# A GpSimd power for the inverse root of the variances, and loops written out, in a four-layer convolution tower

## The chip, the cores and the metric

The kernel runs on one core of one Trainium2 chip. The metric is the device time of one execution in microseconds (us); the time given is the median of several runs. The profile is one execution, recorded by the hardware profiler.

## The reference, cut to what matters

The input is 64 clips of 10240 samples. Each clip goes through four strided 1-D convolutions with 128 channels. After each of them every time step is normalised over its channels and passed through a relu:

```python
def _cnorm(x, g, b):
    m = jnp.mean(x, axis=1, keepdims=True)
    v = jnp.var(x, axis=1, keepdims=True, ddof=1)
    return (x - m) * jax.lax.rsqrt(v + EPS) * g[None, :, None] + b[None, :, None]

h = relu(_cnorm(_conv(x, conv0_w, conv0_b, 5, 3), n0_w, n0_b))      # 64 x 128 x 2048
h = relu(_cnorm(_conv(h, conv1_w, conv1_b, 4, 2), n1_w, n1_b))      # 64 x 128 x 512
h = relu(_cnorm(_conv(h, conv2_w, conv2_b, 2, 1), n2_w, n2_b))      # 64 x 128 x 256
h = relu(_cnorm(_conv(h, conv3_w, conv3_b, 2, 1), n3_w, n3_b))      # 64 x 128 x 128
```

A three-layer perceptron (128 to 512 to 512 to 1, with gelu) gives each of the 128 time steps an importance, by which they are pooled to 64. Attention within groups of clips' tokens and a routed two-layer feed-forward part follow; the change does not touch them.

## The kernel before, in words

The channels lie on the 128 partitions, the time steps on the free axis. Each engine has its own program, and the programs meet only at semaphores, which count up through the whole kernel. There are four stages: a statistics stage (to about 133 us) that prepares the first layer's normalised patches, the convolution rounds (about 134 to 836 us), the perceptron (to 1083 us) and the pooling, attention and expert part (to the end).

**Convolution rounds.** Clips go in 16 groups of four, and `step(g, par)` is one round; there are 19 (g = 0 to 18), since the layers of a group are spread over rounds. In round g TensorE runs, in this order: `conv1` for clip 0 of group g (24 matmuls of 128x512); `variances`, which sums the squares of the seven tiles that round g-1 made into one PSUM bank, V; `conv1` for the clips 1, 2 and 3; `conv3` for group g-2; and two tiles of `conv2` for group g-1. Matmuls of `conv0` for the next clip and the seven broadcasts `bcast` of the inverse roots are put between them as fills. Rounds 16, 17 and 18 have no `conv1`: they drain the pipeline.

**One clip's hand-offs.** A `conv0` result goes to ScalarE (`relu0`, L456), from there to VectorE (`low0`, L629), four times for a clip. Then GpSimd copies four border columns (`borders0`, L383), and only then may `conv1` of that clip start (its wait for `h0_pads`).

**The inverse roots of a round.** VectorE takes V to `vs` = variance + EPS (L674, 128x512). It then makes the reciprocal in four parts of 128 columns (L683), put between its four `low0` of clip 2. ScalarE takes the square root of all four (L507) behind its `centre` of clip 1, giving `rs`. VectorE splits `rs` into three bf16 parts with four operations (L688 to L699), the first of them behind the first `low0` of clip 3; the result `RS` feeds the broadcasts. `normalise` (L639), a relu on ScalarE (L488), `split` (L658, L660) and GpSimd's `borders` (L392, L393) follow for each tile.

**Loops.** `each_iteration` issues the rounds 0 to 2 and 15 to 18 one after another, and the rounds 3 to 14 in a hardware loop of six turns with two rounds each. In it the counts that waits compare with are computed in registers. `mlp_steps` does the same for the 16 steps of the perceptron: 0, 1 and 12 to 15 written out, 2 to 11 in a loop of five turns. The sync engine's loop over its loads of R is of its own and stays.

Of the kernel before, what the change touches and what calls it, by code (L numbers as in the profile page):

```python
# [9 lines left out]
ALU = mybir.AluOpType  # L10
ACT = mybir.ActivationFunctionType
AX = mybir.AxisListType

P = 128
# [75 lines left out]
def until(eng, sem, count):  # L90

    if isinstance(count, int) and count <= 0:
        return
    eng.wait_ge(sem, count)
# [9 lines left out]

def each_iteration(eng, step, before_last=None):

    for g in range(LOOP_FROM):
        step(g, g % 2)
    with eng.Fori(0, (LOOP_TO - LOOP_FROM) // 2) as i:
        for d in range(2):  # L110
            step(i * 2 + (LOOP_FROM + d), (LOOP_FROM + d) % 2)
    for g in range(LOOP_TO, LAST + 1):
        if g == LAST and before_last:
            before_last()
        step(g, g % 2)
# [32 lines left out]
def has(g, what):  # L148

    if not isinstance(g, int):  # L150
        return True
    return {"conv1": g < NG, "conv2": 0 <= g - 1 < NG, "conv3": 0 <= g - 2 < NG, "next": g + 1 < NG,
            "batch": 0 <= g - 1 and g <= LAST}[what]
# [33 lines left out]
def convolutions(nc, a, outer, bank, F, cols, ident, mlp_weights):  # L187
# [3 lines left out]
    with ExitStack() as ctx:  # L191
# [165 lines left out]
        @block.gpsimd  # L357
        def _(pool):


            pool.wait_ge(x_in, 16)
            W = STEP_T * STR0

            def stage(i):
                for d in range(2):
                    waits_behind(pool, x_in, 16, (turned, i * 2 + (d - 1)))
                    nc.gpsimd.tensor_copy(xst[:, d, 0:W + 5], xs[:, bass.ds(i * (2 * W) + d * W, W + 5)]).then_inc(staged, 1)

            def low(c, k):

                m = c * NTAP + k
                pool.wait_ge(mid_ready, m + 1)
                nc.gpsimd.tensor_tensor(S[:, m % SR, 2, :], rt[:, m % 2, :], S[:, m % SR, 1, :], ALU.subtract)\
                    .then_inc(low_ready, 1)

            statistics(pool, stage, lambda c: None, low, 2)

            def borders0(clip, slot):

                waits_behind(pool, x_in, 16, (h0_low, clip * 4 + 4), (conv1_done, clip - 1))  # L380
                t = A0[:, slot]
                for (r, c), (r1, c1) in (((2, 0), (2, 1)), ((3, 0), (1, 1)), ((0, T1 + 1), (2, T1)), ((1, T1 + 1), (1, T1))):
                    nc.gpsimd.tensor_copy(t[:, :, r, c:c + 1], t[:, :, r1, c1:c1 + 1].bitcast(F32))\  # L383
                        .then_inc(h0_pads, 1)

            def borders(g, n, tile):
                level, s = tile
                if level == 3:
                    return
                waits_behind(pool, x_in, 16, (al_done, splits_before(g) + n + 1))  # L390
                buf, w, c = (A1, T2, slice(s, s + 1)) if level == 1 else (A2, T3, slice(2 * s, 2 * s + 2))
                nc.gpsimd.tensor_copy(buf[:, :, 1, c, 0:1], buf[:, :, 1, c, 1:2].bitcast(F32)).then_inc(a_pads, 1)  # L392
                nc.gpsimd.tensor_copy(buf[:, :, 0, c, w + 1:w + 2], buf[:, :, 0, c, w:w + 1].bitcast(F32))\  # L393
                    .then_inc(a_pads, 1)

            borders0(0, 0)

            def step(g, par):
                norms = tiles_of(g, norm_tiles, FULLN)
                if has(g, "conv1"):  # L400
                    for s in range(3):
                        borders0(g * 4 + (s + 1), (s + 1) % 2)
                for n in range(len(norms)):
                    borders(g, n, norms[n])
                if has(g, "next"):
                    borders0(g * 4 + 4, 0)

            each_iteration(pool, step)

        @block.scalar  # L410
        def _(act):
# [83 lines left out]
            def step(g, par):  # L495
                tiles = tiles_of(g, conv_tiles, FULL)
                norms = tiles_of(g, norm_tiles, FULLN)
                conv1 = has(g, "conv1")
                if conv1:
                    for s in range(2):  # L500
                        for r in range(4):
                            relu0(g * 4 + (s + 1), (s + 1) % 2, r)
                        centre(g, par, s, tiles[s])
                if has(g, "batch"):
                    act.wait_ge(iv_done, g * 4)
                    until(act, parts_done, g * 4 - 6)
                    nc.scalar.activation(rs[:, :], iv[:, :], ACT.Sqrt).then_inc(rs_done, 1)  # L507
                if conv1:
                    for r in range(4):
                        relu0(g * 4 + 3, 1, r)  # L510
                    centre(g, par, 2, tiles[2])
                relus = [lambda n=n: relu(g, par, n, norms[n]) for n in range(len(norms))]
                centres = [lambda n=n: centre(g, par, n, tiles[n]) for n in range(3 if conv1 else 0, len(tiles))]
                ahead = [lambda r=r: relu0(g * 4 + 4, 0, r) for r in range(4)] if conv1 and has(g, "next") else []
                if conv1:
                    order = relus[:4] + centres[:1] + ahead[:1] + relus[4:5] + ahead[1:2] + relus[5:6] + centres[1:2] \
                        + relus[6:] + ahead[2:] + centres[2:]
                else:
                    order = relus + centres
                for work in order:  # L520
                    work()
# [4 lines left out]
        def _(dve):  # L526
# [138 lines left out]
            def step(g, par):  # L665
                norms = tiles_of(g, norm_tiles, FULLN)
                conv1 = has(g, "conv1")
                batch = has(g, "batch")
                if conv1:
                    for r in range(4):  # L670
                        low0(g * 4 + 1, 1, r)
                if batch:
                    dve.wait_ge(var_done, g)
                    nc.vector.tensor_scalar(vs[:, :], V[:, :], 1.0 / (P - 1), EPS, ALU.mult, ALU.add)\  # L674
                        .then_inc(vs_done, 1)
                for part, r in ((0, 0), (1, 1), (None, 2), (2, 3), (3, None)):
                    if conv1 and r is not None:
                        low0(g * 4 + 2, 0, r)
                    if batch and part is not None:
                        if part == 0:  # L680
                            dve.wait_ge(vs_done, g)
                        c = slice(part * P, (part + 1) * P)
                        nc.vector.reciprocal(iv[:, c], vs[:, c]).then_inc(iv_done, 1)  # L683
                if conv1:
                    low0(g * 4 + 3, 1, 0)
                if batch:
                    dve.wait_ge(rs_done, g)
                    nc.vector.tensor_copy(mt[:, :], rs[:, :]).then_inc(parts_done, 1)  # L688
                    dve.wait_ge(parts_done, g * 4 - 3)
                    nc.vector.scalar_tensor_tensor(rr[:, :], mt[:, :], minus[:, 0:1], rs[:, :], ALU.mult, ALU.add)\  # L690
                        .then_inc(parts_done, 1)
                if conv1:
                    low0(g * 4 + 3, 1, 1)
                if batch:
                    dve.wait_ge(parts_done, g * 4 - 2)
                    nc.vector.tensor_copy(mt[:, :], rr[:, :]).then_inc(parts_done, 1)
                    dve.wait_ge(parts_done, g * 4 - 1)
                    until(dve, spread, norms_before(g))
                    nc.vector.scalar_tensor_tensor(RS[:, :], mt[:, :], minus[:, 1:2], rr[:, :], ALU.mult, ALU.add)\  # L699
                        .then_inc(parts_done, 1)  # L700
                if conv1:
                    low0(g * 4 + 3, 1, 2)
                    low0(g * 4 + 3, 1, 3)

                for n in range(9):
                    if n < len(norms):
                        normalise(g, par, n, norms[n])
                    if 0 <= n - 2 < len(norms):
                        split(g, par, n - 2, norms[n - 2])
                    if n >= 5 and conv1 and has(g, "next"):  # L710
                        low0(g * 4 + 4, 0, n - 5)
# [203 lines left out]

def mlp_steps(eng, step):

    step(0, 0)
    step(1, 1)
    with eng.Fori(1, NG // 2 - 2) as i:  # L920
        for d in range(2):
            step(i * 2 + d, d)
    for i in range(NG - 4, NG):
        step(i, i % 2)


# [866 lines left out]
```

## Time and profile before

| | |
|---|---|
| median of three runs | 1342.48 us (1341.9 to 1343.13) |
| the profiled execution | 1341.94 us, its span 1340.0 us |
| busy: TensorE / VectorE / ScalarE / GpSimd | 84% / 60% / 50% / 15% |
| rounds with a `conv1` and a set of inverse roots | g = 1 to 15, 15 rounds |
| rounds with a set of inverse roots and no `conv1` | g = 16 to 18, 3 rounds |

The profile is read by time rather than by total, since the stages have different limits. In a timeline row the number in brackets is the idle time of the engine just before the row, with the instruction that ended it. PE is TensorE, DVE VectorE, ACT ScalarE, POOL GpSimd.

### The profile page before, as it was taken

The page shows a single profiled execution, that of the slowest core. Times are in us where ns is not written, and L with a number is a line of the kernel's source. Part 1 is how long each engine was busy: PE and PEld are TensorE (multiplying, and loading weights), DVE is VectorE, ACT ScalarE, POOL GpSimd, SP SyncE. Part 2 cuts the span into 40 slices and gives each one's busy share as a digit, 9 for nine tenths or more (in the row PEclk, how much of TensorE's full clock was granted, in tenths as well). Part 3 has the DMA queues.
Part 4 walks back from the last instruction along what each step waited for, and adds up shares of the span by engine and source line. Part 5 has one row for each costly group of instructions (what it writes and reads, how often), then busy time and mean ns, then how long its engine had stood idle before and what let it go on. Part 6 is the DMA issues. An engine that isn't in the chain of part 4 may idle for free. (4 is left out here: it accounts for less than half of the span.)

```text
span 1340.0 us, 18903 instructions
## 1 busy us (share of the span) xinstructions
PE 1120.9 (84%) x5178; PEld 806.9 (60%) x5178; DVE 804.6 (60%) x1828; ACT 663.5 (50%) x1317; POOL 195.5 (15%) x618
## 2 busy tenths in 40 slices
PE   4560889999999999999999963899999956688876
PEld 3550556666666666666666631677777745577675
DVE  7996355667766667766667656443333438855840
ACT  1443345566556566555666542333443425465563
POOL 1344000111000111000111000000000346431000
PEclk9555889999999999999999975899999977687696
DMA  3234211111111111111111100000000020111212
GB/s 139 65 94 127 80 54 40 42 52 41 40 53 40 40 50 41 40 53 40 40 49 30 40 0 2 1 1 0 0 2 0 1 81 1 56 44 43 72 48 56
DMA packets 57392, 56.86 MB, mean 42 GB/s; under 512 B 15126, under 2 KB 49410, under 8 KB 56834
## 3 DMA queue, kind: packets, MB, share of 16 engines
q1 hardware_dynamic: 56514, 56.11, 13.8%
q8 instruction: 20, 0.33, 0.1%
q10 hardware_dynamic: 832, 0.20, 0.1%
q14 instruction: 26, 0.21, 0.1%
HBM read 36.16 MB, written 11.53 MB: 36 GB/s over the span
## 5 line engine op out<-in xcount | busy, mean ns | idle before, releaser
L784 PE MATMUL bank<-A,wc 128*128 128x512 f32 x1536 | 440.8, 433 | 19.2 <-POOL A L383 19.2
L784 PEld LDWEIGHTS bank<-A,wc 128*128 128x128 f32 x1536 | 295.7, 193 | 97.5 <-issue 22.7
L629 DVE SCALAR_TENSOR_TENSOR A<-bank,A 128x512 fp32r<-128x512 f32 x256 | 171.8, 682 | 160.2 <-ACT A L456 159.9
L456 ACT ACTIVATE A<-bank 128x512 fp32r<-128x512 f32 x256 | 151.4, 599 | 134.8 <-PE bank L770 129.5
L1158 PE MATMUL bank<-Z,W 128*128 128x512 f32 x768 | 182.0, 393 | 4.3 <-issue 4.3
L804 PE MATMUL bank<-A,wc 128*128 128x512 f32 x576 | 165.1, 434 | 5.6 <-POOL A L393 5.5
L1158 PEld LDWEIGHTS bank<-Z,W 128*128 128x128 f32 x768 | 145.5, 190 | 36.5 <-issue 4.7
L1084 ACT ACTIVATE Z<-bank,cols 128x512 f32<-128x512 f32 x128 | 87.5, 690 | 149.0 <-PE bank L1158 148.7
L467 ACT ACTIVATE Y<-bank,bc 128x512 f32<-128x512 f32 x112 | 77.0, 688 | 134.8 <-PE bank L784 90.6
L770 PE MATMUL bank<-R,W 108*128 108x512 bf16 x256 | 101.7, 399 | 37.3 <-DMA R<-scratch 32.5
L804 PEld LDWEIGHTS bank<-A,wc 128*128 128x128 f32 x576 | 111.3, 195 | 32.6 <-POOL A L393 11.9
L1119 DVE CAST Z<-Z 128x512 fp32r<-128x512 f32 x64 | 28.4, 444 | 134.9 <-ACT Z L1084 134.9
L639 DVE TENSOR_TENSOR N<-bank,Y 128x512 f32<-128x512 f32 x112 | 76.9, 688 | 34.1 <-PE bank L842 33.9
L488 ACT ACTIVATE AF<-N,cols 128x512 f32<-128x512 f32 x96 | 81.4, 854 | 31.4 <-DVE N L639 31.1
L383 POOL CAST A<-A 128x2 fp32r<-128x2 f32 x256 | 36.0, 189 | 406.2 <-DVE A L629 319.3
L770 PEld LDWEIGHTS bank<-R,W 108*128 108x128 bf16 x256 | 24.9, 98 | 106.0 <-issue 81.2
L469 ACT ACTIVATE sq<-bank,bc 128x512 f32<-128x512 f32 x112 | 76.4, 682 | 0.0
L747 PE MATMUL bank<-TG,XT 86*128 86x176 f32 x128 | 42.9, 487 | 31.5 <-DVE var L592 31.5
L660 DVE TENSOR_TENSOR A<-AF,A 128x512 fp32r<-128x512 f32 x96 | 66.6, 693 | 3.3
L842 PE MATMUL bank<-RS,selB 128*128 128x512 bf16 x112 | 45.7, 412 | 25.1 <-DVE RS L699 22.1
L683 DVE RECIPROCAL iv<-vs 128x128 f32<-128x128 f32 x72 | 64.7, 927 | 0.1
L997 POOL TENSOR_TENSOR cs_less_n<-csT,iota 128x520 f32<-128x520 f32 x16 | 21.8, 1362 | 242.3 <-ACT csT L988 242.3
(161 smaller groups left out, 1400.9 us busy)
## 6 DMA issues: line engine op xcount, KB each, us to landing
R<-scratch SPq DMA_DIRECT2D x192, 144.0 KB
scratch<-S SPq DMA_DIRECT2D x44, 192.0 KB, 2.1
GW<-wx SPq DMA_DIRECT2D x128, 64.5 KB, 1.9
xs<-in_xpad SPq DMA_DIRECT2D x1, 2562.5 KB, 11.3
wx<-in_wr SPq DMA_DIRECT2D x1, 2064.0 KB
out<-O SPq DMA_DIRECT2D x16, 128.0 KB, 2.0
wraw<-in_wconv SPq DMA_DIRECT2D x1, 1024.0 KB, 5.4
R<-in_mlp SPq DMA_DIRECT2D x1, 1024.0 KB, 5.2
```

The costliest lines, as they stand in the source:

```text
L456: nc.scalar.activation(A0[:, slot, 0, r, 1:T1 + 1], P0[r % 2][:, :], ACT.Relu).then_inc(h0_high, 1)
L467: nc.scalar.activation(Y[:, par, row_of(tile), :], src[:, :], ACT.Identity, bias=bias)
L469: nc.scalar.activation(sq[:, square_of(tile, par), :], src[:, :], ACT.Square, bias=bias).then_inc(y_done, 1)
L488: nc.scalar.activation(dst, src, ACT.Relu, scale=cols[:, CG + level - 1:CG + level], bias=cols[:, CN + level - 1:CN + level]).then_inc(rel ...
L629: nc.vector.scalar_tensor_tensor(A0[:, slot, 1, r, 1:T1 + 1], P0[r % 2][:, :], 0.0, A0[:, slot, 0, r, 1:T1 + 1].bitcast(F32), ALU.max, ALU ...
L639: nc.vector.tensor_tensor(N[:, slot, :], RB[norms_par(g, par, n)][:, :], Y[:, 1 - par, row_of(tile), :], ALU.mult)\
L660: nc.vector.tensor_tensor(lo, src, hi.bitcast(F32), ALU.subtract).then_inc(al_done, 1)
L770: nc.tensor.matmul(P0[r % 2][:, :], W0[:, :], R[0:K0ROWS, slot, :].rearrange("p (e r q) -> p r e q", e=2 * CHUNKS, r=4)[:, r], start=True, ...
L784: mm = nc.tensor.matmul(CONV[s % 2][:, :], wc[:, w, tap, :], A0[:, s % 2, x, r, o:o + T1], start=(n == 0), stop=(n == 23))
L804: mm = nc.tensor.matmul(dst[:, :], wc[:, wp, first + tap, :], buf[:, x, psi, cl, o:o + w], start=(n == 0), stop=(n == 11))
L1084: nc.scalar.activation(dst, bank[at][:, :], ACT.Gelu, bias=cols[:, b:b + 1]).then_inc(z_gelu, 1)
L1158: mm = nc.tensor.matmul(bank[at][:, :], lhs, rhs, start=(k == 0), stop=(k == 3 * depth - 1))
```

## The change

Three things are changed. All rounds and all perceptron steps are written out, with no hardware loop, so that the counts of their waits are constants. VectorE's four reciprocals and ScalarE's square root of each round are removed. In their place GpSimd computes `rs` as `vs` to the power of `iv`, where `iv` is now a 128x512 tensor filled once with -0.5. The power stands in GpSimd's program between the borders of clip 1 and those of clip 2, and it waits for `vs` of its round.

```diff
 def each_iteration(eng, step, before_last=None):
-    for g in range(LOOP_FROM):
-        step(g, g % 2)
-    with eng.Fori(0, (LOOP_TO - LOOP_FROM) // 2) as i:
-        for d in range(2):
-            step(i * 2 + (LOOP_FROM + d), (LOOP_FROM + d) % 2)
-    for g in range(LOOP_TO, LAST + 1):
+    for g in range(LAST + 1):
         if g == LAST and before_last:
             before_last()
         step(g, g % 2)
...
+            nc.gpsimd.memset(iv[:, :], -0.5).then_inc(iv_done, 1)
             borders0(0, 0)
             def step(g, par):
                 norms = tiles_of(g, norm_tiles, FULLN)
                 if has(g, "conv1"):
-                    for s in range(3):
+                    borders0(g * 4 + 1, 1)
+                if has(g, "batch"):
+                    until(pool, parts_done, g * 4 - 6)
+                    pool.wait_ge(iv_done, 1)
+                    pool.wait_ge(vs_done, g)
+                    nc.gpsimd.tensor_tensor(rs[:, :], vs[:, :], iv[:, :], ALU.pow).then_inc(rs_done, 1)
+                if has(g, "conv1"):
+                    for s in range(1, 3):
                         borders0(g * 4 + (s + 1), (s + 1) % 2)
...
-                if has(g, "batch"):
-                    act.wait_ge(iv_done, g * 4)
-                    until(act, parts_done, g * 4 - 6)
-                    nc.scalar.activation(rs[:, :], iv[:, :], ACT.Sqrt).then_inc(rs_done, 1)
...
                     if batch and part is not None:
-                        if part == 0:
-                            dve.wait_ge(vs_done, g)
-                        c = slice(part * P, (part + 1) * P)
-                        nc.vector.reciprocal(iv[:, c], vs[:, c]).then_inc(iv_done, 1)
+                        pass
...
 def mlp_steps(eng, step):
-    step(0, 0)
-    step(1, 1)
-    with eng.Fori(1, NG // 2 - 2) as i:
-        for d in range(2):
-            step(i * 2 + d, d)
-    for i in range(NG - 4, NG):
+    for i in range(NG):
         step(i, i % 2)
```

## Rows read from the trace of the kernel before

**Rows 1.** The page: the span, and TensorE's busy time.

```profile
span 1340.0 us, 18903 instructions
PE 1120.9 (84%) x5178; PEld 806.9 (60%) x5178; DVE 804.6 (60%) x1828; ACT 663.5 (50%) x1317; POOL 195.5 (15%) x618
```

**Rows 2.** Busy time by stretch: rounds 1 to 14, and the draining rounds.

```profile
188.45:736.37 547.92, 530.96 (x2287) 348.93 (x2285) 368.36 (x598) 325.44 (x515) 56.92 (x384) 1.00 0.15 44
...
775.50:836.50 61.00, 25.30 (x82) 13.27 (x81) 36.76 (x59) 18.30 (x25) 2.71 (x16) 0.66 0.00 0
```

**Rows 3.** TensorE's waits, 188 to 736 us: us in total, times, longest.

```profile
PE bank L784 <- POOL A L383: 13.5, 29, 1.0
PE bank L804 <- POOL A L393: 2.1, 12, 0.2
```

**Rows 4.** Timeline of round 9 (in the loop), up to clip 2's conv1.

```profile
503.18 0.50 PE L784 MATMUL bank<-A,wc 128*128 128x512 f32 x1
503.31 0.69 DVE L674 TENSOR_SCALAR vs<-bank 128x512 f32<-128x512 f32 x1 [2.41 <-PE bank L831]
508.16 0.60 ACT L456 ACTIVATE A<-bank 128x512 fp32r<-128x512 f32 x1 [0.81 <-PE bank L770]
508.79 0.69 DVE L629 SCALAR_TENSOR_TENSOR A<-bank,A 128x512 fp32r<-128x512 f32 x1 [0.71 <-ACT A L456]
509.60 0.56 POOL L383 CAST A<-A 128x2 fp32r<-128x2 f32 x4 [8.02 <-DVE A L629]
510.30 0.49 PE L784 MATMUL bank<-A,wc 128*128 128x512 f32 x1 [0.34 <-POOL A L383]
```

**Rows 5.** The same round, up to clip 3's conv1.

```profile
511.27 0.63 ACT L507 ACTIVATE rs<-iv 128x512 f32<-128x512 f32 x1
511.80 1.24 ACT L456 ACTIVATE A<-bank 128x512 fp32r<-128x512 f32 x2
...
515.98 1.28 DVE L629 SCALAR_TENSOR_TENSOR A<-bank,A 128x512 fp32r<-128x512 f32 x2
...
518.08 0.50 PE L784 MATMUL bank<-A,wc 128*128 128x512 f32 x1 [0.58 <-POOL A L383]
```

**Rows 6.** TensorE's timeline in round 2, which is written out.

```profile
222.20 0.50 PE L784 MATMUL bank<-A,wc 128*128 128x512 f32 x1
...
229.24 0.49 PE L784 MATMUL bank<-A,wc 128*128 128x512 f32 x1 [0.26 <-POOL A L383]
...
236.83 0.50 PE L784 MATMUL bank<-A,wc 128*128 128x512 f32 x1 [0.50 <-POOL A L383]
```

**Rows 7.** Busy time: perceptron step 1 (written out), step 4 (loop).

```profile
861.28:876.08 14.80, 14.80 (x69) 11.29 (x68) 5.33 (x10) 5.88 (x9) 0.00 (x0) 1.00 0.00 1
905.68:920.48 14.80, 14.80 (x69) 11.29 (x68) 5.34 (x10) 5.79 (x9) 0.00 (x0) 1.00 0.00 0
```

**Rows 8.** Timeline of round 16, the first that drains.

```profile
778.84 0.69 DVE L674 TENSOR_SCALAR vs<-bank 128x512 f32<-128x512 f32 x1 [6.92 <-PE bank L831]
779.56 3.39 DVE L683 RECIPROCAL iv<-vs 128x128 f32<-128x128 f32 x4
782.98 0.63 ACT L507 ACTIVATE rs<-iv 128x512 f32<-128x512 f32 x1 [6.17 <-DVE iv L683]
783.64 0.43 DVE L688 CAST mt<-rs 128x512 bf16<-128x512 f32 x1 [0.69 <-ACT rs L507]
...
786.16 1.03 PE L842 MATMUL bank<-RS,selB 128*128 128x512 bf16 x2 [7.38 <-DVE RS L699]
```

**Rows 9.** Groups by line, VectorE and GpSimd: count, then busy and mean ns.

```profile
L683 DVE RECIPROCAL iv<-vs 128x128 f32<-128x128 f32 x72 | 64.7, 927 | 0.1
...
L1003 POOL TENSOR_TENSOR steps_between<-above 128x512 f32<-128x512 f32 x16 | 16.9, 1057 | 1.3
```

**Rows 10.** Busy time and granted clock: after two 2.1 us waits, and around a 4.3 us wait.

```profile
170.79:177.61 6.82, 4.55 (x11) 2.58 (x11) 2.38 (x4) 1.80 (x3) 0.56 (x4) 0.50 0.22 65
...
843.20:850.00 6.80, 4.64 (x11) 3.70 (x12) 1.99 (x4) 0.00 (x0) 0.00 (x0) 0.50 0.00 0
```

## The prediction

> **What bounds the kernel now.** I read the page first: the span is 1340.0 us and TensorE is busy for 84% of it [rows 1]. Then I cut the span into stages. In a row of such a cut stand the stretch's length, the busy time of TensorE, of its weight loads, of VectorE, ScalarE and GpSimd, and behind these the granted clock as a share of 2.4 GHz. From 188 to 736 us TensorE is busy 531.0 of 547.9 us at a clock of 1.00, while GpSimd is busy 56.9 [rows 2]. So the steady rounds are bound by TensorE, and whatever leaves VectorE or ScalarE there pays only where TensorE waits. The draining rounds differ: TensorE is busy 25.3 of 61.0 us [rows 2]. The list of waits then says what TensorE waits for in the steady rounds: 13.5 us, 29 times, for GpSimd's border copies of `conv1`, and 2.1 us, 12 times, for those of `conv2` [rows 3]. That second wait comes 12 times, as many as there are rounds in the loop. The timeline of one round last shows how much room each hand-off has, and this is what the forecast hangs on.
>
> **The loops.** The same work stands in the trace in both forms, so this part needs no assumption. `conv1` of clip 1 takes from 503.18 to 510.30, 7.12 us, in a round of the loop [rows 4] and from 222.20 to 229.24, 7.04 us, in one that is written out [rows 6]: 0.08. `conv1` of clip 2 takes from 510.30 to 518.08, 7.78 us, in the loop [rows 4, 5] and from 229.24 to 236.83, 7.59 us, outside: 0.19 [rows 6]. The wait at `conv2` is 2.1/12 = 0.17 us a round [rows 3]; I take all of it as the loop's. Together 0.44 us, times 12 rounds: 5.3 us gained. It can't be much more, since all waits of 188 to 736 us sum to 17 us [rows 2]; at least the first two terms, 3.2 us, should show. In the perceptron the gain is nothing: a step takes 14.80 us with TensorE busy for all of it, in the loop and outside [rows 7].
>
> The Trainium skill (Runtime: NRT & Kernel Launch, Instruction fetch mechanics) says that a taken branch can break the sequential prefetch of instructions and stall the engine. By that rule the perceptron's five turns would cost something; the two equal steps show that here they don't, so by the trace this rule adds nothing to the 5.3 us.
>
> **What leaves ScalarE and VectorE.** The reciprocals are hidden in steady rounds: the last `low0` before the border copy starts at 508.79 because it waited 0.71 us for ScalarE, not because a reciprocal was ahead of it [rows 4]. What covers them is the four-step chain of fills, and that stays. The square root does matter a little. It runs at 511.27, and the first two `relu0` of clip 3 come right behind it at 511.80 [rows 5]; without it the first could start about 0.5 us earlier. At the end of that chain VectorE runs the last two `low0` back to back from 515.98 to 517.26, GpSimd copies the borders, and TensorE waits 0.58 us [rows 5], 0.50 us outside the loop [rows 6]. Moving the start of the chain up by 0.5 us takes back between nothing and 0.50 us of it. I take 0.30, since the split of `rs` between the `low0` moves up only as far as each `conv0` lets it. In 15 rounds that is 4.5 us (0 to 7.5).
>
> **What the power costs.** It starts when `vs` is there: 503.31 + 0.69 = 504.00, about 504.1 with the hand-off. Behind it in GpSimd's queue stand the borders of clip 2, which now begin at 509.60 and which TensorE awaits [rows 4]. So the power has 509.6 - 504.1 = 5.5 us of cover. Each us beyond it moves the start of clip 2's `conv1` by a us, and everything behind it, in 15 rounds. VectorE's own wait for `rs` then doesn't add: its `low0` of clip 3 moves with `conv1`, and comes after the borders that come after the power. Call the duration X. Steady rounds cost 15 x max(0, X - 5.5).
>
> In the three draining rounds nothing covers it. From the end of `vs` (779.53) to the first use of `rs` (783.64) pass 4.1 us, in which the reciprocals take 3.39 and the root 0.63 [rows 8]. TensorE waits 7.38 us for the end of this chain [rows 8]. The power with its hand-offs (0.1) takes their place: 3 x (X - 4.0), a gain if it is short.
>
> **How long the power takes.** No row shows one. From below: GpSimd's plain two-input operation of the same shape, 1.06 us [rows 9]. From above I go by iterative functions. VectorE's reciprocal takes 3.39 us for 512 columns back to back [rows 8], against 0.69 for a plain operation on it [rows 4]: 4.9 times, or 5.4 times by the mean of 0.927 for 128 columns [rows 9]. At the same ratio one such function would take GpSimd 5.2 to 5.7 us. A power of a tensor by a tensor needs at least two, a logarithm and an exponential, so 10.4 to 11.4. Code that overlaps the two, element by element, would lie between one and two. The plain subtraction is near in shape and far in arithmetic, the reciprocal the other way round; I go by the arithmetic and take the middle, X = 8.0 us, and keep 1.06 and 11.4 as the ends.
>
> The Trainium skill (GPSIMD Engine Reference, Performance versus the Vector engine) has GpSimd about twice as slow as VectorE on a two-input operation; the rows here have 1.06 against 0.69, 1.5 times. An estimate by the page, two times the reciprocal's 3.39 to 3.7, would be some 7 us, and the sum below would be near 1364 in place of 1382.
>
> **The sum.** From the profiled execution's own 1341.94 us, whose span is 1340.0: - 5.3 (loops) - 4.5 (ScalarE) + 15 x 2.5 = 37.5 (clip 2's `conv1` late) + 3 x 4.0 = 12.0 (draining rounds) = 1381.6. The median of the runs lies 0.5 above the profiled one, so 1382. In general T = 1332.1 + 3(X - 4.0) + 15 max(0, X - 5.5). It crosses the time before at X = 5.8 us.
>
> **Rivals.**
>
> *The power fits (the other side).* If X is at most 5.5 us, no steady round feels it, the loops' and ScalarE's gains stay, and the draining rounds change by 3(X - 4.0). That is 1337 at 5.5, 1332 at 4.0, 1323 at 1.06. For it speaks that GpSimd runs plain operations within 1.5 times of VectorE, and that 8.02 us of its time before the borders are idle [rows 4]. Against it speaks what a reciprocal costs. It decides at X = 5.8, one place: the start of clip 2's borders.
>
> *The power is very long and the clock falls too.* At X = 11.4 the wait in each round is 6 us and the sum 1443. After two waits of 2.1 us TensorE was granted 0.50, that is 1.2 GHz, for 6.8 us, and likewise around a wait of 4.3 us [rows 10]; the waits for the borders, up to 1.0 us long, left it at 1.00 from 188 us on [rows 2, 3]. A stretch of 6.8 us at half speed costs 3.4 us; in 15 rounds 51, so 1494 at X = 11.4 and more above it. At my 8.0 the wait is about 2.8 us once a round, and I count no loss of clock.
>
> *The two parts cancel.* X between 5.6 and 6.0 gives 1340 to 1345.
>
> *The written-out program is starved of instructions.* The written-out rounds and steps in the trace run no slower than those in the loop [rows 6, 7], so I give it little. Half a us for each of 22 rounds and steps that were in loops would turn the 5.3 us gained into 6 lost, 1393 in all.
>
> **How the numbers follow.** Forecast, X from 6.0 to 11.4 without a loss of clock: 0.39, own range 1345 to 1443. Very long: 0.15. Fits: 0.38. Cancels: 0.06. Starved: 0.02, on the slow side. The fitting case is nearly as likely, and only the unmeasured X separates them. The range goes from 1325 (X = 1.6, little is below that) to 1495 (the long case's beginning), and leaves out about 0.17. Slower by over 0.2%: 0.39 + 0.15 + 0.02 = 0.56. Faster by over 0.2%: 0.38. Within 0.2%, about what a measurement of this kernel tells from no change: 0.06.
>
> **What would show it.** Right: power rows on GpSimd of some 8 us; in the steady rounds TensorE's wait before clip 2's `conv1` grown from 0.34 to about 2.8 us with GpSimd as its releaser, the borders of clip 2 directly behind the power, and each round longer by some 1.8 us (2.5 less 0.44 and 0.30). The wait before clip 3's `conv1` should shrink from 0.58 to 0.3 or less, and the wait at `conv2` vanish. In round 16 `rs` should come X + 0.1 after `vs`, and TensorE wait about 11.4 us. The perceptron's steps should stay at 14.80 us. Wrong: GpSimd's power under 5.5 us, a clock below 1.00 in the rounds, or VectorE standing at its wait for `rs` while clip 3's first `low0` is long done, which would mean a later place decides.

## The result: the time more than doubles

The changed kernel takes 2746.5 us (median of 4 runs), against 1342.2 beside it: 2.047 times as long, 95% interval 2.044 to 2.050. The profiled execution took 2746.2 with a span of 2744.3. The forecast was 1382 with a range to 1495: the side was right, the size wrong by far.

The page has the cause in one group. These are its lines on the busy times, on the granted clock, on the power, on two of TensorE's groups and on VectorE's first use of `rs` (busy us, mean ns of one, idle time before them).

```profile
PE 1151.6 (42%) x5161; PEld 828.9 (30%) x5178; DVE 750.7 (27%) x1756; ACT 652.1 (24%) x1299; POOL 1673.8 (61%) x637
...
PEclk7585766757577575766757576675655559997777
...
L402 POOL TENSOR_TENSOR rs<-vs,iv 128x512 f32<-128x512 f32 x18 | 1478.8, 82158 | 62.3 <-DVE vs L673 62.3
L780 PE MATMUL bank<-A,wc 128*128 128x512 f32 x1536 | 470.8, 457 | 1160.4 <-POOL A L378 1160.4
...
L800 PE MATMUL bank<-A,wc 128*128 128x512 f32 x576 | 165.9, 436 | 5.5 <-POOL A L388 5.5
...
L684 DVE CAST mt<-rs 128x512 bf16<-128x512 f32 x18 | 7.5, 418 | 247.0 <-POOL rs L402 247.0
```

One power of 128x512 takes 82.16 us, where 8.0 was assumed and 11.4 was the upper end. GpSimd went from 195.5 busy us [rows 1] to 1673.8, and TensorE's idle time before `conv1` grew to 1160 us, which GpSimd's border copies end.

Round 9 in the timeline answers to [rows 4]. `vs` comes at the same point, and everything then follows the power.

```profile
1127.33 0.69 DVE L673 TENSOR_SCALAR vs<-bank 128x512 f32<-128x512 f32 x1 [2.41 <-PE bank L827]
...
1128.19 82.16 POOL L402 TENSOR_TENSOR rs<-vs,iv 128x512 f32<-128x512 f32 x1 [2.59 <-DVE vs L673]
...
1210.31 0.55 POOL L378 CAST A<-A 128x2 fp32r<-128x2 f32 x4
1210.91 0.80 PE L780 MATMUL bank<-A,wc 128*128 128x512 f32 x1 [76.94 <-POOL A L378]
...
1212.83 0.69 DVE L628 SCALAR_TENSOR_TENSOR A<-bank,A 128x512 fp32r<-128x512 f32 x1 [79.33 <-ACT A L459]
1213.44 0.42 DVE L684 CAST mt<-rs 128x512 bf16<-128x512 f32 x1
```

The borders of clip 2 stand right behind the power, and `conv1` of clip 2 starts 0.6 us after they begin: 76.94 us of waiting in place of the 0.34 of [rows 4]. VectorE never waits for `rs` here: `mt` follows `low0` of clip 3 at once. That holds in every steady round: the 247.0 us of the page's last line are three waits of some 82.3 us, those of the draining rounds. The order of events is the one forecast; the length isn't, nor, as shown below, the clock.

In round 16, which answers to [rows 8], nothing covers the power.

```profile
1949.69 0.69 DVE L673 TENSOR_SCALAR vs<-bank 128x512 f32<-128x512 f32 x1 [6.91 <-PE bank L827]
1950.56 82.14 POOL L402 TENSOR_TENSOR rs<-vs,iv 128x512 f32<-128x512 f32 x1 [7.33 <-DVE vs L673]
...
2035.65 0.63 PE L838 MATMUL bank<-RS,selB 128*128 128x512 bf16 x1 [86.01 <-DVE RS L695]
```

TensorE waits 86.0 us there, against 7.38 [rows 8]; some of it is a matmul record that is missing ahead of the row. In rounds 17 and 18 the same wait is 85.6.

The last view of this kernel is busy time by stretch in round 9 (length; busy TensorE, weight loads, VectorE, ScalarE, GpSimd; granted clock): during the power, around the restart of `conv1`, and the rest of the round. The fourth row, which answers to [rows 7], is a step of the perceptron that was in the loop before.

```profile
1137.90:1209.50 71.60, 0.00 (x0) 0.00 (x0) 0.00 (x0) 0.00 (x0) 71.60 (x1) 0.50 0.00 0
1209.50:1216.40 6.90, 5.49 (x14) 3.65 (x15) 2.76 (x5) 1.20 (x2) 1.36 (x5) 0.53 0.01 2
1216.40:1237.53 21.13, 20.97 (x89) 14.26 (x89) 15.30 (x27) 13.88 (x22) 3.00 (x20) 1.00 0.14 42
...
2297.76:2312.56 14.80, 14.80 (x70) 11.29 (x69) 5.33 (x10) 5.87 (x10) 0.00 (x0) 1.00 0.00 1
```

While TensorE waits, its clock is at 0.50 (1.2 GHz), and it stays there after `conv1` has begun again, for 5.1 us in round 9 and for 3.0 to 6.3 us in the 15 rounds. So clip 2's `conv1` is also slow: from start to start it took 8.40 to 9.89 us, 137.5 in 15 rounds, where 15 written-out ones of before would take 7.59 each. The formula of the prediction gives 1332.1 + 3 x 78.16 + 15 x 76.66 = 2716.5 at X = 82.16. The profile is 29.7 above it. Clip 2's `conv1` gives 28.1 of that (137.5 less 15 x 7.29, the 7.59 with the 0.30 taken off that the sum had assumed), and the wait at `conv2`, which didn't go, 2.0 (L800 above); the small rest has the other sign. The 28.1 are a net figure: the same `conv1` takes 7.03 us at full clock without its later wait (run 5 below), so the clock costs 137.5 - 15 x 7.03 = 32 us, and the sum had taken 4 us too little off for ScalarE's root.

### The profile page after: what moved, and what is told of

The parts are those of the page before. It is cut to its first block and busy times, and to the rows that moved or that the text cites. A ratio compares the mean times of both kernels' runs of the same rounds, so it can differ in the third digit from the quotient of the medians.

```text
span 2744.3 us, 17286 instructions
## 1 busy us (share of the span) xinstructions
PE 1151.6 (42%) x5161; PEld 828.9 (30%) x5178; DVE 750.7 (27%) x1756; ACT 652.1 (24%) x1299; POOL 1673.8 (61%) x637
## 5 line engine op out<-in xcount | busy, mean ns | idle before, releaser
L402 POOL TENSOR_TENSOR rs<-vs,iv 128x512 f32<-128x512 f32 x18 | 1478.8, 82158 | 62.3 <-DVE vs L673 62.3
L780 PE MATMUL bank<-A,wc 128*128 128x512 f32 x1536 | 470.8, 457 | 1160.4 <-POOL A L378 1160.4
L780 PEld LDWEIGHTS bank<-A,wc 128*128 128x128 f32 x1536 | 315.9, 206 | 1243.7 <-POOL A L378 1176.5
L800 PE MATMUL bank<-A,wc 128*128 128x512 f32 x576 | 165.9, 436 | 5.5 <-POOL A L388 5.5
L838 PE MATMUL bank<-RS,selB 128*128 128x512 bf16 x95 | 39.0, 411 | 260.6 <-DVE RS L695 257.2
L387 POOL CAST A<-A 128x2 fp32r<-128x2 f32 (+1 forms) x96 | 18.5, 193 | 193.8 <-DVE A L659 193.8
L766 PE MATMUL bank<-R,W 108*128 108x512 bf16 x256 | 108.7, 427 | 37.3 <-DMA R<-scratch 32.4
L800 PEld LDWEIGHTS bank<-A,wc 128*128 128x128 f32 x576 | 111.7, 196 | 33.0 <-POOL A L388 12.0
L838 PEld LDWEIGHTS bank<-RS,selB 128*128 128x128 bf16 x112 | 10.7, 97 | 292.0 <-DVE RS L695 259.5
L684 DVE CAST mt<-rs 128x512 bf16<-128x512 f32 x18 | 7.5, 418 | 247.0 <-POOL rs L402 247.0
```

Of the source, the lines that this page charges most:

```text
L402: nc.gpsimd.tensor_tensor(rs[:, :], vs[:, :], iv[:, :], ALU.pow).then_inc(rs_done, 1)
L766: nc.tensor.matmul(P0[r % 2][:, :], W0[:, :], R[0:K0ROWS, slot, :].rearrange("p (e r q) -> p r e q", e=2 * CHUNKS, r=4)[:, r], start=True, ...
L780: mm = nc.tensor.matmul(CONV[s % 2][:, :], wc[:, w, tap, :], A0[:, s % 2, x, r, o:o + T1], start=(n == 0), stop=(n == 23))
L800: mm = nc.tensor.matmul(dst[:, :], wc[:, wp, first + tap, :], buf[:, x, psi, cl, o:o + w], start=(n == 0), stop=(n == 11))
```

## The experiments

All times are medians, and each ratio is to the kernel before, run on the same chip beside it.

**1. Only the loops written out.** Both loop bodies become plain loops of the generator, as in the change; VectorE and ScalarE keep their work.

```diff
-    with eng.Fori(0, (LOOP_TO - LOOP_FROM) // 2) as i:
...
+    for g in range(LAST + 1):
...
-    with eng.Fori(1, NG // 2 - 2) as i:
...
+    for i in range(NG):
```

> Only the loops are written out; reciprocals on VectorE and the root on ScalarE stay. The prediction's step says 5.3 us less than before, 1337: 0.08 + 0.19 + 0.17 us in each of 12 rounds. The rival: the 0.17 us at conv2 isn't the loop's, since in the changed kernel, written out as it is, TensorE still waits 5.5 us for the borders of L388; then only 0.27 x 12 = 3.2 us go, 1339. A second rival, that the longer program itself costs part of the 28 us by which the changed kernel is over the sum with the measured power, would give 1342 plus up to 28. The perceptron's steps stay at 14.80 us in each case.

Measured: 1338.4 us, ratio 0.997 (0.996 to 0.998), so 4.2 us less (2.7 to 5.5). TensorE's waits from 190 to 733 us (us in total, times, longest) answer to [rows 3], and the starts of the last three `conv1` of round 9 to [rows 4] and [rows 5]:

```profile
PE bank L779 <- POOL A L378: 11.9, 29, 1.0
PE bank L799 <- POOL A L388: 2.1, 12, 0.2
```

```profile
502.07 0.50 PE L779 MATMUL bank<-A,wc 128*128 128x512 f32 x1
...
509.11 0.49 PE L779 MATMUL bank<-A,wc 128*128 128x512 f32 x1 [0.26 <-POOL A L378]
...
516.70 0.49 PE L779 MATMUL bank<-A,wc 128*128 128x512 f32 x1 [0.52 <-POOL A L378]
```

Clip 1's `conv1` now takes 7.04 us and clip 2's 7.59, as in the rounds that were always written out; the 12 waits at `conv2` are all still there. So 0.27 us a round is the loop's, not 0.44. By the trace the rounds give 12 x 0.27 = 3.2 us; the interval holds both this and the 5.3 forecast, and it is the wait that tells them apart.

**2. The power, with the loops kept.** The other half of the change alone. The edit is against the changed kernel, and the perceptron gets its loop back in the same way.

```diff
+    with eng.Fori(0, (LOOP_TO - LOOP_FROM) // 2) as i:
+        for d in range(2):
+            step(i * 2 + (LOOP_FROM + d), (LOOP_FROM + d) % 2)
...
```

> The power in place of reciprocal and root, with both hardware loops kept. If the power alone makes the change slow, this is 3 to 5 us above the changed kernel, about 2750. If the written-out program has a part in the 28 us that the sum with X = 82.16 leaves over (2716.5 against 2746.5), it is up to 28 us below it, about 2720.

Measured: 2749.7 us, ratio 2.048 (2.044 to 2.051), within the interval of the full change. The longer program has no part in the 29.7 us.

**3. The power by its size.** Seven operations on tensors of their own, in GpSimd's idle time in the perceptron stage.

```diff
+            nc.gpsimd.tensor_tensor(tr[:, 0:1], tx[:, 0:1], te[:, 0:1], pw)
+            nc.gpsimd.tensor_tensor(tr[:, 16:32], tx[:, 16:32], te[:, 16:32], pw)
+            nc.gpsimd.tensor_tensor(tr[:, 64:128], tx[:, 64:128], te[:, 64:128], pw)
+            nc.gpsimd.tensor_tensor(tr[0:32, 128:192], tx[0:32, 128:192], te[0:32, 128:192], pw)
+            nc.gpsimd.tensor_tensor(tr[:, 192:256], tb[:, 192:256], te[:, 192:256], pw)
+            nc.gpsimd.tensor_tensor(tr[:, 256:320], tx[:, 256:320], te[:, 256:320], ALU.mult)
+            nc.gpsimd.tensor_tensor(tr[:, 320:384], tx[:, 320:384], th[:, 320:384], pw)
```

> The kernel before, with seven more GpSimd operations on tensors of their own, in the perceptron's stage where GpSimd is idle; the output is unaffected. Powers with exponent -0.5 of 1, 16 and 64 columns by 128 partitions; 64 columns by 32 partitions; 64 columns of a base of 1234.5 in place of 1.7; a multiply of 64 columns; 64 columns with exponent 2. If the cost goes by the column, 64 columns take 82.16 x 64/512 = 10.3 us, 16 columns 2.6 and 1 column under 0.4, the 32 partitions change nothing, and the multiply takes about 0.2 to 0.3. If a fixed cost of each instruction (or of its first use) is a part, one column takes several us. If base or exponent decide, the last power or that of 1234.5 differs by more than a tenth. The time stays at that of before, within 0.2%, since some 45 us of powers fit into the 242 us that GpSimd waits there.

Measured: 1344.6 us in the one run. GpSimd's timeline (start, duration), in the order of the diff:

```profile
839.14 1.34 POOL L1072 TENSOR_TENSOR trial<-trial 128x1 f32<-128x1 f32 x1 [20.25 <-DMA iota<-in_iota]
839.72 3.50 POOL L1073 TENSOR_TENSOR trial<-trial 128x16 f32<-128x16 f32 x1
843.19 11.06 POOL L1074 TENSOR_TENSOR trial<-trial 128x64 f32<-128x64 f32 x1
854.22 10.79 POOL L1075 TENSOR_TENSOR trial<-trial 32x64 f32<-32x64 f32 x1
864.99 10.71 POOL L1076 TENSOR_TENSOR trial<-trial 128x64 f32<-128x64 f32 x1
875.50 0.31 POOL L1077 TENSOR_TENSOR trial<-trial 128x64 f32<-128x64 f32 x1
875.78 10.98 POOL L1078 TENSOR_TENSOR trial<-trial 128x64 f32<-128x64 f32 x1
```

By the distance from start to start, one column takes 0.58 us, 16 take 3.47 and 64 take 11.03 (the first row's own 1.34 overlaps the next). From 16 columns on that is 0.16 us a column, at 64 as at 512 ((82.16 - 11.06)/448 = 0.159). A quarter of the partitions, another base or the exponent 2 change it by less than 5%. The multiply of the same 64 columns takes 0.31, so the power is some 35 times a plain operation here, and by [rows 9] 78 times at 512 columns. What the time goes to inside the instruction isn't seen in a trace and stays open.

**4. No inverse root at all.** It leaves out reciprocal and root, with the loops kept, so its time is the most that a replacement of these two operations can reach.

```diff
-                    nc.scalar.activation(rs[:, :], iv[:, :], ACT.Sqrt).then_inc(rs_done, 1)
...
-                        nc.vector.reciprocal(iv[:, c], vs[:, c]).then_inc(iv_done, 1)
...
-                    nc.vector.tensor_copy(mt[:, :], rs[:, :]).then_inc(parts_done, 1)
+                    nc.vector.tensor_copy(mt[:, :], vs[:, :]).then_inc(parts_done, 1)
...
```

> Leaves out reciprocal and root: the variances themselves go on in place of the inverse roots, so the output is not the reference's. It is what any replacement could gain at most, with the loops kept. By the prediction's terms: 4.5 us in the steady rounds (ScalarE's root gone, the wait before clip 3's conv1 down from 0.58 to about 0.3) and 3 x 4.0 in the draining rounds, so 1326. Rival: the root was hidden in the steady rounds too, then only the 12 us, 1330.

Measured: 1319.3 us, ratio 0.983 (0.982 to 0.985), 22.4 us less, more than either theory gave. Rows of its timeline answer to [rows 8], [rows 4] and [rows 5]: the first broadcast of round 16, and the `conv1` of clips 2 and 3 in round 9.

```profile
771.73 1.04 PE L835 MATMUL bank<-RS,selB 128*128 128x512 bf16 x2 [3.30 <-DVE RS L692]
```

```profile
504.42 0.49 PE L777 MATMUL bank<-A,wc 128*128 128x512 f32 x1 [0.33 <-POOL A L383]
...
511.57 0.49 PE L777 MATMUL bank<-A,wc 128*128 128x512 f32 x1 [0.15 <-POOL A L383]
```

The draining rounds give 3 x (7.38 - 3.30) = 12.2 us, as forecast. In the steady rounds clip 2's `conv1` took 7.15 us in place of 7.78 in the loop, 7.04 in place of 7.59 outside: 12 x 0.63 + 3 x 0.55 = 9.2 us, where the prediction took 4.5 and bounded it by 7.5. So a cheap inverse root was worth 1.7% at best, and the loops 0.3% more.

**5. The root one place later on ScalarE.** Is it its place or its result that makes the wait before clip 3? The loops are written out too, as in run 1.

```diff
+                if conv1:
+                    relu0(g * 4 + 3, 1, 0)
                 if has(g, "batch"):
                     act.wait_ge(iv_done, g * 4)
...
-                    for r in range(4):
+                    for r in range(1, 4):
                         relu0(g * 4 + 3, 1, r)
```

> Loops written out, and ScalarE's root put behind the first relu0 of clip 3 in place of ahead of it; nothing else. The free root took 0.63 us off the wait before clip 3's conv1 in a loop round (7.78 to 7.15) and 0.55 in a written-out one (7.59 to 7.04), twice what the prediction took for it. If it is the place of the root on ScalarE that makes this wait, moving it takes back most of the 0.55: 15 x 0.4 to 0.55 = 6 to 8 us below the written-out kernel, about 1331. If it is the root's result, which VectorE would then get no sooner, or the reciprocals, the time stays at that of the written-out kernel, 1338.

Measured: 1329.5 us, ratio 0.992 (0.990 to 0.993), against 0.997 (0.996 to 0.998) for the loops alone: some 7 us are the move's. The timeline of a steady round, to be held against [rows 5]:

```profile
504.24 0.50 PE L781 MATMUL bank<-A,wc 128*128 128x512 f32 x1 [0.26 <-POOL A L378]
...
505.19 0.60 ACT L451 ACTIVATE A<-bank 128x512 fp32r<-128x512 f32 x1
505.66 0.64 ACT L504 ACTIVATE rs<-iv 128x512 f32<-128x512 f32 x1
505.81 0.69 DVE L626 SCALAR_TENSOR_TENSOR A<-bank,A 128x512 fp32r<-128x512 f32 x1 [0.63 <-ACT A L451]
...
506.42 0.42 DVE L685 CAST mt<-rs 128x512 bf16<-128x512 f32 x1
```

`mt` still comes directly behind the first `low0`, but both come some 0.55 us earlier: `low0` 1.57 us after clip 2's `conv1` starts (at 504.24), against 2.12 before. Clip 2's `conv1` then takes 7.02 to 7.04 us in each of the 15 rounds, 8.3 us less in all than in run 1. It was the root's place, and one line moved gives what the change was to give in the steady rounds, and more than the 4.5 us forecast for it.

**6. In the draining rounds, root before reciprocal.** On top of run 5; ScalarE reads the variances from PSUM and takes the root, VectorE the reciprocal of that.

```diff
+                if g >= NG:
+                    act.wait_ge(var_done, g)
+                    act.wait_ge(iv_done, g * 4 - 4)
+                    nc.scalar.activation(vs[:, :], V[:, :], ACT.Sqrt, scale=1.0 / (P - 1), bias=epsb[:, :])\
+                        .then_inc(vs_done, 1)
...
-                if batch:
+                if batch and conv1:
...
-                        nc.vector.reciprocal(iv[:, c], vs[:, c]).then_inc(iv_done, 1)
+                        nc.vector.reciprocal((iv if conv1 else rs)[:, c], vs[:, c]).then_inc(iv_done, 1)
```

> As the run before it, and in the three draining rounds ScalarE takes the root straight from the PSUM bank (with the scale and EPS in it) and VectorE the reciprocal of that. One operation of 0.69 us and one hand-off leave the chain that TensorE waits for, 7.38 us in each of these rounds. If that chain sets these rounds, as 3 x 4.08 us in the free-root run say, it gives 3 x 0.7 = 2.1 us, some 1329. If the hand-off from PSUM to ScalarE is as slow as what it replaces, nothing.

Measured: 1326.8 us, ratio 0.989 (0.988 to 0.991), the fastest version that computes all, though its interval overlaps that of run 5 (0.990 to 0.993), so that the further gain rests on the trace. Its chain in round 16:

```profile
765.49 0.69 ACT L505 ACTIVATE vs<-bank,epsb 128x512 f32<-128x512 f32 x1 [2.03 <-PE bank L835]
766.21 3.39 DVE L687 RECIPROCAL rs<-vs 128x128 f32<-128x128 f32 x4 [7.62 <-ACT vs L505]
769.63 0.43 DVE L692 CAST mt<-rs 128x512 bf16<-128x512 f32 x1
```

From the start of the first operation to `mt` it is 4.14 us, against 4.80 [rows 8]: 0.66 in each of three rounds. TensorE's wait for it is 7.12, 6.71 and 6.69 us in the three, against 7.78, 7.39 and 7.36 in run 5.

**7 to 9. A dead power of 32, 48 and 96 columns.** The kernel before with all its work, and one more power at the change's place, on constant tensors; nothing reads the result. Only the width differs among the three.

```diff
                 if has(g, "conv1"):
-                    for s in range(3):
+                    borders0(g * 4 + 1, 1)
+                if has(g, "batch"):
+                    pool.wait_ge(vs_done, g)
+                    nc.gpsimd.tensor_tensor(tr[:, :], tx[:, :], te[:, :], ALU.pow)
+                if has(g, "conv1"):
+                    for s in range(1, 3):
```

> The kernel before (loops, reciprocals and root kept) and one more power on GpSimd, of 128x32, at the place of the change's power, behind the same wait for vs; nothing reads it. It takes 0.95 + 32 x 0.158 = 6.0 us by the sizes measured. With 5.5 us of cover it makes clip 2's conv1 0.5 us late in 15 rounds: 7 us more, about 1349. If the cover is larger than the prediction has it (another hand-off is late anyway), nothing.

> The dead power again, of 128x48: between the 5.43 us measured for 32 columns and the 15.67 for 96 lies 0.16 us a column, so 8.0 us, the very length that the prediction took. By its formula the steady rounds lose 15 x (8.0 - 5.5) = 37.5 us over this run's kernel before, about 1379 in all, with the clock at 1.00 and each clip 2 conv1 starting 2.5 us later than before. If a wait of 2.8 us a round is already enough to bring the clock down, clip 2's conv1 takes more than 7.78 us and the time is 15 x 1 to 2 us higher, 1394 to 1409. The draining rounds gain up to 1 us each if GpSimd's borders there come late.

> The same with 128x96: 0.95 + 96 x 0.158 = 16.1 us, 10.6 over the cover, so 159 us in 15 rounds, 1501, if the length of the power is all that counts. If a wait of 11 us also brings the clock down to 1.2 GHz at the start of clip 2's conv1, which the changed kernel's rounds show (8.4 to 9.9 us for clip 2's conv1 against 7.0), 15 x 1 to 3 us come on top: 1515 to 1545. The draining rounds stay as they were, since nothing in them waits for this power.

| columns | power | time | ratio | clip 1's conv1, a loop round |
|---|---|---|---|---|
| 0 (before) | | 1341 to 1342 | 1 | 7.12 us |
| 32 | 5.43 us | 1341.1 | 1.000 (0.999 to 1.001) | 7.08 |
| 48 | 8.03 us | 1380.9 | 1.031 (1.027 to 1.034) | 9.56 |
| 96 | 15.67 us | 1523.4 | 1.136 (1.134 to 1.138) | 17.21 |

The last column runs to the start of clip 2's `conv1`, which the borders behind the power gate. With 32 columns (the run's timeline of GpSimd and TensorE):

```profile
502.48 5.43 POOL L409 TENSOR_TENSOR trial<-trial 128x32 f32<-128x32 f32 x1 [2.50 <-DVE vs L684]
507.97 0.56 POOL L385 CAST A<-A 128x2 fp32r<-128x2 f32 x4
508.66 0.50 PE L794 MATMUL bank<-A,wc 128*128 128x512 f32 x1 [0.32 <-POOL A L385]
```

The cover of 5.5 us holds to a tenth: 5.43 costs nothing, 8.03 costs 2.44 us a round, 15.67 costs 10.1. The 48 columns are the length that the prediction assumed, and give 38.7 us more, where its formula has 37.5 for the steady rounds. But the clock wasn't left out rightly. Two rounds of that run (48 columns), each clip 2's `conv1` behind a wait of 2.76 us:

```profile
490.38:497.47 7.09, 7.00 (x29) 4.62 (x30) 5.30 (x9) 2.46 (x5) 0.56 (x4) 1.00 0.11 33
532.42:541.06 8.64, 8.56 (x29) 5.63 (x30) 5.45 (x9) 2.44 (x5) 0.56 (x4) 0.80 0.09 28
```

In 7 of the 15 rounds of this profile the clock fell to 0.50 for 3.4 us, 0.6 to 1.5 us after `conv1` had begun again, and `conv1` took 8.64 or 8.65 us; in the others it took 7.01 to 7.09, less than the 7.78 of before. A late `conv1` finds ScalarE with its `centre` and root done, so the wait before clip 3 goes. That gains some 10 us in 15 rounds and the clock takes some 11, which cancels here; of the 38.7 us, 36.7 are the later start of clip 2. The times of the four runs, 1378.9 to 1389.1, go with the mean granted clock (0.885 in the fastest, 0.877 in the slowest), so the number of such rounds may well differ from run to run.

With 96 columns the clock falls in every round (8.61 to 9.46 us), and the time is 182 us over, not the 159 of the length alone: 151 are the delay, some 16 the slower `conv1`, and some 16 come behind the steady rounds. I had expected nothing there, but from clip 3's `conv1` in round 15 to the first matmul of the perceptron it is 93.4 us against 77.05. GpSimd's `borders` stand behind the dead power there too, and TensorE's waits for them at `conv2` grew from 3.4 to 10.9 us; and the last dead power ends at 1018.6 us, 1.5 before the perceptron's first matmul, for which TensorE waits 10.0 us against 3.1. Round 17:

```profile
977.96 15.65 POOL L409 TENSOR_TENSOR trial<-trial 128x96 f32<-128x96 f32 x1 [12.56 <-DVE vs L684]
993.57 0.19 POOL L394 CAST A<-A 128x4 fp32r<-128x4 f32 x1
```

## Why the prediction was wrong, step by step

**The power's duration: the step that failed.** It read "A power of a tensor by a tensor needs at least two, a logarithm and an exponential, so 10.4 to 11.4", took 8.0 and kept 11.4 as the upper end. Measured: 82.16. Run 3 shows 0.16 us a column, within 5% the same for two bases, two exponents and a quarter of the partitions. With 82.16 in place of 8.0 the prediction's own formula gives 2716.5, 1384 of the change's 1404 us are this term (3 x 78.16 + 15 x 76.66), and run 2 shows that the power makes the time without the other half of the change. The argument's fault is in its kind: the reciprocal's ratio to a plain operation was measured on VectorE and says nothing of how GpSimd makes a power, and "at least two" functions is a lower bound that was used as an upper one. No row bounded a power from above, and the honest end of the range was open. My rival with a very long power had the right mechanism, clock included, with a seventh of the length; it priced the clock at 3.4 us a round, where 32/15 = 2.1 were measured.

**The place and the cover.** Right: 5.5 us before clip 2's borders, us for us beyond it (runs 7 to 9), and no added wait of VectorE for `rs` in the steady rounds (the page's 247.0 us are those of the draining rounds).

**The draining rounds.** Right: 3 x (X - 4.0) gives 234 us, and TensorE's wait grew by 78.2 us in rounds 17 and 18. The 12.2 us of run 4 confirm the 4.0.

**The loops.** Two terms right (0.08 and 0.19), the third wrong: the 0.17 at `conv2` stays without the loop (run 1). The wait does come in the rounds 3 to 14, those of the loop, but it does so with the loop and without it: these 12 are also just the rounds that normalise all seven tiles and have a next group, so the count could not tell the loop from the rounds' own work. The perceptron's zero was right, 14.80 us a step. The Trainium skill (Runtime: NRT & Kernel Launch, Instruction fetch mechanics) ties the stall of a taken branch to a target outside the pages of instructions at hand, so the rule by itself did not say that these turns must cost something. The 14.80 us in both forms show that none did here.

**ScalarE's root.** Right mechanism, mis-sized: 0.30 a round assumed, 0.55 to 0.63 measured (runs 4 and 5). The 9.2 us of 15 rounds also lie above the bound of 7.5, which had counted the wait alone.

**The clock.** "At my 8.0 the wait is about 2.8 us once a round, and I count no loss of clock": wrong in 7 rounds of 15 (the 48 columns). That the sum would have held at 8.0 us all the same (38.7 us more, against 37.5 by the formula) is luck: the wait before clip 3 went at the same time. The trace of before already spoke against it. This is the stretch just ahead of the first one of [rows 10]:

```profile
165.00:170.79 5.79, 3.66 (x16) 2.29 (x14) 0.98 (x2) 2.24 (x4) 0.00 (x0) 1.00 0.00 0
```

The first of the two waits of 2.1 us ends at 170.56, and the clock is at 0.50 from 170.79 on. The second wait ends at 173.85, inside the slow stretch and not ahead of it. So one wait shorter than 2.8 us had already gone with a fall of the clock.

**A slip without effect.** By its own formula the cancelling case, X from 5.6 to 6.0, spans 1338 to 1346 and not 1340 to 1345.

## What to carry to other kernels

An operation that no row of the trace shows has no upper price: measure it once by itself, at two sizes, in idle time of the engine, before it is built into a loop. An engine that is 15% busy has room only up to the next thing queued behind the new work, here 5.5 us, and a chain of waits turns each us beyond that into a us of the bound engine and some of its clock. Before work is moved to another engine, try its place on the present one: one line's move gave 0.5% here.

## What the runs showed of the hardware that was not expected

GpSimd's power of two fp32 tensors takes 0.58 us for one column of 128 partitions, 3.47 for 16, 11.0 for 64 and 82.16 for 512, 0.16 us a column from 16 on; a plain two-input operation takes 0.31 for 64 columns and 1.06 for 512 [rows 9]. After a wait of 2.76 us TensorE's clock fell to 1.2 GHz in 7 of 15 rounds of one profile and not in the other 8, with the same work around it. What decides between them was not tried.
